# Values of two chunks behind the products, zero products at the rows' sums and first takes, last sums on VectorE, three part buffers

**Profiler page.** The page is one execution under the profiler, slowest core; times in us unless marked ns, Lnnn a source line. Parts: engine busy times, 40 slices in busy tenths (PEclk is TensorE's granted clock), DMA queues, the critical chain, the costliest instruction groups (busy, mean ns, idle before and its releaser), DMA issues.

```text
span 762.2 us, 15006 instructions
## 1 busy us (share of the span) xinstructions
PE 720.5 (95%) x5070; PEld 356.4 (47%) x5071; DVE 445.4 (58%) x613; ACT 624.5 (82%) x895; POOL 202.7 (27%) x194
## 2 busy tenths in 40 slices
PE   8899997988999999999999999999999998999976
PEld 4599986432222222222222222222222235799965
DVE  5622222866596587678669569669559648422212
ACT  6588850547999999999999999999999976488830
POOL 6477772360000000000000000000000001577770
PEclk9999998997999999999999999999999999999996
DMA  9333313153101001001101100100100001111115
GB/s 298 112 95 117 97 50 129 37 163 109 64 18 43 29 16 43 35 9 42 37 9 39 41 15 29 42 21 21 42 0 0 1 1 56 35 51 50 47 49 172
DMA packets 24949, 43.19 MB, mean 57 GB/s; under 512 B 4474, under 2 KB 16222, under 8 KB 23944
## 3 DMA queue, kind: packets, MB, share of 16 engines
q1 hardware_dynamic: 19144, 31.24, 12.6%
q0 software_dynamic: 4608, 8.93, 3.6%
q10 hardware_dynamic: 1152, 2.46, 0.9%
HBM read 30.74 MB, written 12.32 MB: 56 GB/s over the span
## 4 chain that ended last, share of the span: by engine, by line
PE 66%; ACT 9%; issue 8%; DMA 6%; POOL 5%; DVE 4%; SPq 1%; ACTq 1%; POOLq 0%; DVEq 0%
PE PS L1384 27%; PE PS L1357 19%; PE PS L752 10%; ACT shared L1429 7%; PE PS L761 5%; POOL y_dram L886 2%; DMA y_dram<-shared,idx 2%; DMA shared<-xn_dram,idx 1%; DMA shared<-y_dram 1%; POOL shared L1164 1%; PE PS L537 1%; PE PS L958 1%; PE PS L744 1%; DMA q_dram<-shared 1%; POOL shared L1162 1%
## 5 line engine op out<-in xcount | busy, mean ns | idle before, releaser
L1429 ACT ACTIVATE shared<-PS 128x1024 f32<-128x1024 f32 x480 | 443.5, 1107 | 8.1 <-PE PS L1357 7.0
L1384 PE MATMUL PS<-shared,vslot 128*32 128x512 f32 x1920 | 257.2, 608 | 0.1
L1357 PE MATMUL PS<-qslot,kslot 64*128 64x512 f32 x1024 | 204.6, 463 | 6.8 <-ACT shared L1429 6.7
L1357 PEld LDWEIGHTS PS<-qslot,kslot 64*128 64x128 f32 x1024 | 86.5, 185 | 249.3 <-ACT shared L1429 243.1
L1678 POOL TENSOR_TENSOR X<-X,bo_rows 128x128 f32<-128x128 f32 x16 | 28.7, 1796 | 411.4 <-PE PS L1357 411.4
L1477 DVE SCALAR_TENSOR_TENSOR XNT<-XNT,cosT 128x2048 f32<-128x2048 f32 x48 | 112.2, 2338 | 1.6
L752 PE MATMUL PS<-xgT,wcur 128*128 128x128 f32 x864 | 109.5, 276 | 1.9 <-ACT xgT L803 1.8
L860 DVE TENSOR_TENSOR hidT<-PS,sg 128x384 f32<-128x384 f32 x72 | 40.2, 558 | 115.7 <-PE PS L752 65.8
L752 PEld LDWEIGHTS PS<-xgT,wcur 128*128 128x128 f32 x864 | 101.8, 191 | 2.8 <-issue 2.8
L879 POOL DMA_INDIRECT shared<-xn_dram,idx x72 | 69.8, 969 | 46.1 <-DVE idx L675 24.8
L1486 DVE STREAM_TRANSPOSE sg<-PS 128x512 f32<-128x512 f32 x16 | 11.5, 717 | 116.9 <-PE PS L1384 116.9
(11 more groups left out here) (180 smaller groups left out, 503.7 us busy)
## 6 DMA issues: line engine op xcount, KB each, us to landing
kslot<-k_dram SPq DMA_DIRECT2D x30, 256.0 KB
shared<-y_dram SPq DMA_DIRECT2D x16, 256.0 KB, 5.4
qslot<-q_dram SPq DMA_DIRECT2D x31, 128.0 KB
xn_dram<-XN ACTq DMA_DIRECT2D x4, 512.0 KB, 5.1
k_dram<-shared SPq DMA_DIRECT2D x4, 512.0 KB, 3.0
q_dram<-shared SPq DMA_DIRECT2D x8, 256.0 KB, 2.8
Wgu<-in_L_ffn_Wg SPq DMA_DIRECT2D x1, 1584.0 KB, 10.0
Wgu<-in_L_ffn_Wu SPq DMA_DIRECT2D x1, 1584.0 KB, 13.6
```

The costliest lines, as they stand in the source:

```text
L1357: last = nc.tensor.matmul(PS[:, TAKE * (t % BUFS) + j, :], kslot[rows, r, kt * P:(kt + 1) * P].bitcast(F32R), qslot[rows, r, c_ // RG * CH ...
L1384: last = nc.tensor.matmul(PS[32 * c_:32 * c_ + 32, V_BANK[r], :], weights, powers, start=(at == 0), stop=(at == NT - 1))
L1429: nc.scalar.activation(EXP[:, u:u + TAKE, :], PS[:, b:b + TAKE, :], ACT.Exp, scale=LN2).then_inc(exped, 1)
```

**Starting point.**

| what | value |
|---|---|
| median of three runs | 762.01 us |
| profiled execution: its own time / its span | 764.01 us / 762.2 us |
| TensorE busy | 720.5 us (95%) |
| ScalarE busy | 624.5 us (82%) |
| VectorE busy | 445.4 us (58%) |
| GpSimd busy | 202.7 us (27%) |
| mean granted TensorE clock | 0.978 |
| exponentials, 480 | 443.5 us, 1107 ns each |
| a row tile normalised on GpSimd (line 560) | 783 ns |

**Computes.**

```python
x = x + 0.5 * ffn(layernorm(x))      # 2048 tokens x 128; 9 experts, top 2, gated, width 352
x = x + attn(layernorm(x))           # 16 heads of 8; key and query = linear part + rotary part
x = x + 0.5 * ffn(layernorm(x))

# attn
ct_q, ct_kv = x @ Wd_q, x @ Wd_kv
query = heads(ct_q @ Wu_q) + heads(rope(ct_q @ Wq_r))
key   = heads(ct_kv @ Wu_k) + heads(rope(x @ Wk_r))
value = heads(ct_kv @ Wu_v)
out   = softmax(query @ key.T / scale) @ value @ Wo       # biases left out here
```

**Patch.** Five edits. At both rows' sums TensorE runs 24 more products of zeros once the last expert output is written, and three after each of the first six pieces (zeros are added into a bank that is being summed, so nothing changes in it). Row tiles 13 to 15 of the attention's normalisation go from ScalarE to GpSimd. The values of chunks 2 and 3 are made after the last products, in banks of their own. The sum of unit 6 joins that of unit 7 on VectorE, the parts have three buffers instead of two, and ScalarE squares the last unit before it rounds it. TensorE runs three products of zeros after the first three takes' scores, and after the scores of the next two.

```diff
+        POOL_ROWS = (13, 14, 15)
@@ attention_norm_scalar
                 for i in range(4 * g, 4 * g + 4):
+                    if i in POOL_ROWS:
+                        continue
                     nc.scalar.activation(XN[:, i, :], X[:, i, :], ACT.Identity, ...
@@ prepare_gpsimd
+            pool.wait_ge(aln.rstd, 2)
+            for i in POOL_ROWS:
+                nc.gpsimd.tensor_scalar(XN[:, i, :], X[:, i, :], mv[:, i, 0:1], rstd[:, i:i + 1], ALU.subtract, ALU.mult).then_inc(aln.xn4, 1)
@@ combine_tensor
+        def add_zeros(count):
+            for _ in range(count):
+                nc.tensor.matmul(PS[:, COMBINE_BANK[-1], 0:PT * P], zeros_b[:, 0:P], zeros_b[:, 0:PT * P], start=False, stop=False)
...
-            for _ in range(24):
-                nc.tensor.matmul(PS[:, COMBINE_BANK[-1], 0:PT * P], zeros_b[:, 0:P], zeros_b[:, 0:PT * P], start=False, stop=False)
+            add_zeros(24)
+            pe.wait_ge(s.y_done, 1)
+            add_zeros(24)
             for q in range(PIECES):
                 pe.wait_ge(s.y_in[q], 16 * (f + 1))
...
                 last.then_inc(s.z, 1)
+                if q < PIECES - 2:
+                    add_zeros(3)
@@ prepare_tensor
+        VALUES_BANK = (2, 2, 6, 7)
...
-                if c_ < NC - 1:
+                if c_ < NC - 2:
                     prepare_values(c_)
...
-                if c_ == NC - 1:
-                    prepare_values(c_)
...
-            pe.wait_ge(mixed, UNITS - 1)
+            norm(UNITS - 2)
+            pe.wait_ge(mixed, UNITS)
+            prepare_values(NC - 2)
             keep_warm(2, 4)
-            norm(UNITS - 2)
-            keep_warm(4, 4)
             norm(UNITS - 1)
-            keep_warm(2, 4)
+            prepare_values(NC - 1)
             pe.wait_ge(nmax_done, 1)
@@ prepare_scalar (the last unit is squared first; a part waits for the write three units before)
+        POOL_UNITS = UNITS - 2
+                if u < UNITS - 1:
+                    part(u)
+                    squares(u)
+                else:
+                    squares(u)
+                    part(u)
@@ prepare_vector
-                if u == UNITS - 1:
+                if u >= POOL_UNITS:
...
+                    nc.vector.tensor_tensor(temp[:, FULL, b, :], temp[:, T1, b, :], temp[:, T2, b, :], ALU.add).then_inc(last_units, 1)
+            add_values(dve, NC - 2)
...
             nc.vector.tensor_scalar(safe[:, :], largest[:, :], (SCORE_SAFE * LOG2E) ** 2, None, ALU.is_le).then_inc(safe_done, 1)
+            add_values(dve, NC - 1)
@@ attention_tensor
                         scores(n, t + BUFS)
+                        if isinstance(n, int) and n == 0 and t < ORDER[0][1]:
+                            keep_warm(3, V_BANK[0])
...
             for t in range(BUFS):
                 scores(0, t)
+            keep_warm(3, V_BANK[0])
             body(0)
```

More of the change, by code:

```diff
@@ L252, in macaron_block @@
         wcur = sb("wcur", [P, WEIGHTS, 2, HC * P], F32)
+        PART_BUFS = 3
         shared = sb("shared", [P, RING_TAKES * TAKE * CH], F32)
@@ L257, in macaron_block @@
         temp = shared[:, 0:6 * CH].rearrange("p (a b n) -> p a b n", a=3, b=2)
-        parts = shared[:, 6 * CH:10 * CH].rearrange("p (b a n) -> p b a n", b=2, a=PARTS)
+        parts = shared[:, 6 * CH:].rearrange("p (b a n) -> p b a n", b=PART_BUFS, a=PARTS)
         EXP = shared[:, :].rearrange("p (u n) -> p u n", n=CH)
@@ L379, in macaron_block @@
         rest1 = sem("rest1")
-        last_unit = sem("last_unit")
+        last_units = sem("last_units")
         square = sem("square")
         norms = sem("norms")
-        parts_out = [sem(f"parts_out{b}") for b in range(2)]
+        parts_out = [sem(f"parts_out{b}") for b in range(PART_BUFS)]
         v_ps = sem("v_ps")
@@ L606, in transpose_rows @@
             for k in range(4):
-                pe.wait_ge(s.xn, 4 * g + k + 1)
+                if 4 * g + k in POOL_ROWS:
+                    pe.wait_ge(s.xn4, 4 * g + k - POOL_ROWS[0] + 1)
+                else:
+                    pe.wait_ge(s.xn, 4 * g + k + 1)
                 last = nc.tensor.transpose(PS[:, 1 if g else 5, k * P:(k + 1) * P], XN[:, 4 * g + k, :], ident)
@@ L1024, in prepare_product @@
             return nc.tensor.matmul(PS[:, bank, :], aw[:, AW[w], :], XNT[:, c_ * CH:(c_ + 1) * CH], start=True, stop=True)
+        VALUES_BANK = (2, 2, 6, 7)
         def prepare_values(c_):
             for i in range(4 * c_, 4 * c_ + 4):
-                last = nc.tensor.matmul(PS[:, 2, i % 4 * P:(i % 4 + 1) * P], XNT[:, i * P:(i + 1) * P], aw[:, AW["uv"], :],
+                last = nc.tensor.matmul(PS[:, VALUES_BANK[c_], i % 4 * P:(i % 4 + 1) * P], XNT[:, i * P:(i + 1) * P], aw[:, AW["uv"], :],
                                         start=True, stop=True)
@@ L1053, in prepare_tensor @@
                     transpose_rows(pe, aln, 3)
-                if c_ >= 1:
+                if c_ == 1:
                     pe.wait_ge(v_done, c_)
-                if c_ < NC - 1:
+                if c_ < NC - 2:
                     prepare_values(c_)
@@ L1076, in prepare_tensor, with parts_written, all_parts_written, part @@
                     norm(2 * c_ - 1)
-            pe.wait_ge(mixed, UNITS - 1)
+            norm(UNITS - 2)
+            pe.wait_ge(mixed, UNITS)
+            prepare_values(NC - 2)
             keep_warm(2, 4)
-            norm(UNITS - 2)
-            keep_warm(4, 4)
             norm(UNITS - 1)
-            keep_warm(2, 4)
+            prepare_values(NC - 1)
             pe.wait_ge(nmax_done, 1)
-            pe.wait_ge(v_done, NC)
+            pe.wait_ge(v_done, NC - 1)
             nc.tensor.transpose(PS[0:1, 2, 0:P], nmax[:, :], ident).then_inc(norms, 1)
             keep_warm(5, 4)
-        def prepare_scalar(act):
+        POOL_UNITS = UNITS - 2
+        def parts_written(eng, u):
+            before = range(u % PART_BUFS, u + 1, PART_BUFS)
+            eng.wait_ge(parts_out[u % PART_BUFS], 16 * sum((1, PARTS)[v % 2] for v in before))
+        def all_parts_written(eng):
+            for u in range(UNITS - PART_BUFS, UNITS):
+                parts_written(eng, u)
+        def prepare_scalar(act):
+            def part(u):
+                if u >= PART_BUFS:
+                    parts_written(act, u - PART_BUFS)
+                nc.scalar.copy(parts[:, u % PART_BUFS, 0, :].bitcast(F32R), temp[:, FULL, u % 2, :]).then_inc(part0, 1)
+            def squares(u):
+                if u >= 2:
+                    act.wait_ge(norms, u - 1)
+                nc.scalar.activation(square_b[:, u % 2, :], temp[:, FULL, u % 2, :], ACT.Square).then_inc(square, 1)
             for u in range(UNITS):
@@ L1091, in prepare_scalar, with add_values @@
                     copy_transposed(act, aln, 3)
-                if u < UNITS - 1:
+                if u < POOL_UNITS:
                     act.wait_ge(full_q, u + 1)
                 else:
[L1095 to L1101, removed]
+                    act.wait_ge(last_units, u - POOL_UNITS + 1)
+                if u < UNITS - 1:
+                    part(u)
+                    squares(u)
+                else:
+                    squares(u)
+                    part(u)
+        def add_values(dve, c_):
+            dve.wait_ge(v_ps, c_ + 1)
+            nc.vector.tensor_tensor(V[:, 4 * c_:4 * c_ + 4, :], PS[:, VALUES_BANK[c_], :].rearrange("p (i d) -> p i d", d=D),
+                                    bc(bv_rows[:, :].unsqueeze(1), [P, 4, D]), ALU.add).then_inc(v_done, 1)
         def prepare_vector(dve):
@@ L1118, in prepare_vector @@
                 last.then_inc(mixed, 1)
-                if u == UNITS - 1:
-                    dve.wait_ge(mixed, UNITS)
+                if u >= POOL_UNITS:
+                    dve.wait_ge(mixed, u + 1)
                     dve.wait_ge(square, u - 1)
                     dve.wait_ge(rest1, u - 1)
[L1124 to L1128, removed]
+                    nc.vector.tensor_tensor(temp[:, FULL, b, :], temp[:, T1, b, :], temp[:, T2, b, :], ALU.add).then_inc(last_units, 1)
+                if b == 0 and c_ < NC - 2:
+                    add_values(dve, c_)
+            add_values(dve, NC - 2)
             dve.wait_ge(part0, UNITS)
-            nc.vector.tensor_tensor(parts[:, 1, 1, :], temp[:, FULL, 1, :], parts[:, 1, 0, :], ALU.subtract).then_inc(last_unit, 1)
+            nc.vector.tensor_tensor(parts[:, (UNITS - 1) % PART_BUFS, 1, :], temp[:, FULL, 1, :], parts[:, (UNITS - 1) % PART_BUFS, 0, :],
+                                    ALU.subtract).then_inc(last_units, 1)
             dve.wait_ge(norms, UNITS)
@@ L1156, in prepare_gpsimd @@
         def prepare_gpsimd(pool):
+            pool.wait_ge(aln.rstd, 2)
+            for i in POOL_ROWS:
+                nc.gpsimd.tensor_scalar(XN[:, i, :], X[:, i, :], mv[:, i, 0:1], rstd[:, i:i + 1], ALU.subtract, ALU.mult).then_inc(aln.xn4, 1)
             for u in range(UNITS - 1):
                 b = u % 2
[L1159 to L1162, removed]
```

(28 more changed lines are left out.)

**Forecast.** The prediction took the chain of waits to run through what the change touches at four places: 1.2 + 0.5 + 1.15 + 1.5 = 4.35 us of gain, so 757.7 us, 8 times in 10 between 755.2 and 760.2.

**Outcome.** The edit hardly moved the run time (-0.31%).

The changed kernel takes 759.28 us (median of 20 runs, 757.11 to 762.24) where the kernel before takes 761.57 us (20 runs beside them): a ratio of 0.9969 with a 95% interval of 0.9957 to 0.9982, so 1.4 to 3.3 us less.

What follows compares the result with a forecast made beforehand.

Steps and rivals of the forecast that it cites:

- End of the kernel: Last six pieces of the rows' sums on TensorE: high clock holds, about 4.3 us for 5.5, 1.2 us gained.
- First sums: At the first rows' sums VectorE's statistics set the pace behind the third piece; only its delay shrinks, 0.5 us gained.
- Three row tiles to GpSimd: Ahead of the first unit's rounding, three of ScalarE's four last row tiles leave for idle GpSimd: 1.15 us gained.
- unit 5's write: In the preparation, GpSimd's rhythm carries the gain to this write at 164.70 us; first query loads and last writes queue behind.
- First takes: In attention's first takes, full clock removes some 3 us of TensorE work; ScalarE's waits for writes remain, so 1.5 us gained.
- the way to a slower kernel: Clock stays low, zero products cost double: about 3 us at the end, 2 us at first sums; near 766 us.

**Why the forecast was near, and which of its terms were not.**

The forecast was 757.7 us with a range of 755.2 to 760.2; the kernel took 759.28 us. Forecast were 4.35 us of gain in four terms, measured about 2.3. The direction and one term held, two were too large, one failed, and the sum was saved by a gain that was not in it. That was luck: without this gain, 1.0 us in the traces, the time would have been about 760.3 us by estimate, just past the range.

The main cause of the measured gain is the edit at the rows' sums, and half of that is an accident of code placement. With this edit alone the kernel was 2.0 us faster than before (0.8 to 3.2). About 1.0 us of it is the wait for the last write of expert outputs, behind which GpSimd sets a marker and the pieces of the rows' sums are loaded: in the kernel before, the load of a 16 KB block of TensorE's program fell into that write's flight, and GpSimd waited 2.41 us for it; with the new zero products of the first sums, which lengthen TensorE's program ahead of this place by 42 products, the block came sooner and the wait was 1.37 us. It was 1.37 us in every kernel whose block came sooner and 2.30 to 2.64 us in every kernel whose block did not, and it fell to 1.37 us in the kernel before when only 42 products were added far from the sums, by writing 14 products of zeros in the second routing as 56 narrower ones (1.2 us faster, interval from 0.1 us slower to 2.6 us faster).

Point by point:

- *End of the kernel, 1.2 us forecast from pieces at the high clock.* The clock did go up, a piece then came every 0.77 us instead of 0.9, and the last six took 4.26 us (750.99 to 755.25) instead of 5.49, as reckoned. But from the marker to the end the four traces with these zeros need 14.1 us on average (13.8 to 14.4) and the four without 14.7 (13.7 to 16.0): about 0.6 us, which is less than the spread of those without. Missed was the start: the 48 zero products begin behind an idle TensorE, at the low clock, and where the clock came back late they pushed the first piece to 5.45 us behind the marker instead of 2.94. Missed too was that the landing of the pieces counts beside the clock: a kernel without these zeros reached 13.74 us at a clock of 0.50, its pieces simply running from the first landing on without a gap, and the one that took 16.0 us waited 1.31 us for a piece to land.
- *First sums, 0.5 us from a shorter delay of VectorE.* The third piece's product got the high clock, but in the changed kernel's trace its data came 0.7 us later behind the marker (6.42 us for 5.68) and took the gain. Between kernels with and without these zeros the first rounding moves by 0.2 to 0.4 us, which is inside the spread of the traces.
- *Three row tiles to GpSimd, 1.15 us.* This held inside the span: up to ScalarE's first rounding of the preparation 1.0 us was gained between the averages of the traces, and passed on to the first exponential without loss. Outside the span these tiles cost 0.3 us, which the forecast had not: the device time is 2.1 us longer than the span in the runs with them and 1.8 in those without. With this part alone the kernel took 1.1 us less by the ratio (interval 0 to 2.1). The forecast also held that unit 5's write rules the order of SyncE's transfers, so that the third part buffer and the late values add little. That fits, though neither was run alone: from the first rounding to the first exponential all kernels took 26.6 to 27.0 us, with these parts or without.
- *First takes, 1.5 us.* This is the step that failed. It took for granted that filling the gaps between the first takes keeps the clock high, and read TensorE as almost always busy there, though it was busy for 4.17 of 5 us where the clock was 0.59. The first to eighth exponential took 9.7 us, as in the kernel before (9.6), and the clock was 1.00 from 165 to 170 us, 0.63 from 170 to 175 and 0.69 from 175 to 180. The change brings the test of the scores' bound forward, and with it the five zero products that stand in front of the first scores. They now end at 169.65 us, while the first query still lands at about 171.8 us, and TensorE is idle for 2.2 us, against about 1.0 us or less in the four kernels that keep the old place. Behind that gap the first six scores took 1.65 us instead of 0.96; the new zero products took 1.46 us a group instead of 0.82 and stood in front of the scores that ScalarE waited for, 2.45 us. The changed kernel without its new zeros at the sums, whose first takes have the same code, took the same 9.7 us with the same waits.

With the gap filled by eight more products the clock stayed at 1.00 and the stretch fell to 7.4 us. So the zeros between the takes did what the forecast wanted of them, once the gap ahead of them was filled too. With the takes' zeros left out and the gap open the stretch was 9.1 us; there the first scores still ran at the high clock, behind 2.2 us of idle time, and the clock fell just behind them (0.50 from 175 to 180 us). So such a gap does not slow the first scores every time, and the filled gap was not tried without the takes' zeros. The forecast had named as the way to a slower kernel that zero products at the low clock cost double in front of work already there: that came true here, and at the end in part.

The sum as the traces have it: 1.0 us for the rows, 1.0 for the program's load, 0.6 at the end, 0.2 to 0.4 at the first sums, nothing or a few tenths lost in the first takes, and 0.3 lost outside the span. That is 2.1 to 2.7 us, against 2.3 (1.4 to 3.3) measured.

The granted clock of a stretch is a mean over two levels, 1.0 and 0.5, as the traces show in single stretches. The Trainium skill, page "TensorE: Matmul & The Clock Gate", Part 1, says the same (the ratio is binary), and that the number of slow products at a kernel's start differs from run to run. In the first takes something like it is seen: in four kernels whose code there is that of the kernel before, the first to eighth exponential took 8.4, 9.3, 9.6 and 9.7 us. So a term that hangs on the clock in a short stretch needs more than one trace; the forecast had one for both of its terms of this kind.

**What to carry to other kernels.**

Zero products in later gaps are worth little if the clock may be lost ahead of them: look at what the work waits for (here a query's landing, 2.2 us behind the last filler, where waits of 1.0 us had left the first scores at the high clock), fill that gap first, and weigh that at the low clock the filler itself stands in the way at nearly double its price (1.46 us for 0.82). When a wait for a DMA changes by about a microsecond with no change to it, look in the DMA view for a row of instruction loads in the same stretch; which transfer a program block hits depends on the number of instructions ahead of it, and moving code by some tens of instructions is an edit of its own. Judge a part of a few tenths of a per cent by the distances between events inside several traces, not by one pair of spans.

**What the runs showed of the hardware.**

- A load of 16 KB of TensorE's program delays a GpSimd-issued indirect write that is in flight with it by about 1 us: the wait behind the last write was 1.37 us in five kernels without that load beside it and 2.30, 2.41 and 2.64 us in three with it. At the first sums such a load came just ahead of or beside the last write in all eight traces, and the wait was 2.03 to 2.54 us. The Trainium skill, page "Runtime: NRT & Kernel Launch", section "Instruction fetch mechanics", says that the program is refilled in blocks of 16 KiB by DMA and that crossing a boundary is mostly hidden. The traces agree on the size (16,384 bytes on the queue whose loads moved with TensorE's code). Hidden it was for TensorE, whose 24 zero products took 5.28 us with the load beside them in the kernel before and 5.28 us without it when only code was moved, but not for the transfer beside it.
- Three products of zeros with 512 columns took 0.82 us as recorded at the high clock and 1.46 us at the low one, in the same place of two kernels that differ by eight products ahead of it.
- With three row tiles on GpSimd the device time was at least 2.0 us longer than the span from the first to the last instruction in every run, 2.1 us as a rule; without them it was 1.8 us and at most 1.9. The cause stays open.
- Three row tiles normalised on GpSimd took 2.35 us (0.78 us each) while VectorE and ScalarE went on with their operations at unchanged lengths (0.74 us for VectorE's mix, 1.65 us for ScalarE's four rows).
